# Fp32 sums on four column tiles, layer 1's weight moved into layer 0, two ReLUs a unit on VectorE

## The chip, the core and the metric

One core of a Trainium2 chip runs the whole kernel. The metric is the device time of one launch in microseconds (us). Five engines work side by side and wait for each other on semaphores: TensorE (PE in the profile, its weight loads PEld), VectorE (DVE), ScalarE (ACT), GpSimd (POOL) and SyncE (SP). GpSimd and SyncE mostly issue DMAs here.

## What is computed

`x` is 8192x64, `adj` is 8192x8192 with about 0.2% ones, the entity embeddings `ent` are 8192x64. `ln` is a layer norm over the 64 features.

```python
# layer 0
scores = (x @ W @ a1)[:, None] + (ent @ W @ a2)[None, :]
e = where(adj > 0, where(scores > 0, scores, 0.2 * scores), -9e15)
x1 = ln(x + elu(softmax(e, axis=1) @ ent + x))
# layer 1
a = (adj == 1)
x2 = ln(x1 + concatenate([a @ x1 / a.sum(1), x1], 1) @ weight + bias)   # weight 128x64
```

## The kernel before

**Layer 0.** The items (rows of `adj`) go in 8 blocks of 1024, the entities in 66 tiles of 125. A step handles one tile of entities for one block: 528 steps. Two tiles are a pair. Each block after the first is cut into two units, an opening one of 17 pairs (34 steps, t = 0 to 33) and a closing one of 16 pairs (32 steps); block 0 has four units. A step of tile g is:

- ScalarE writes ReLU(0.8(s + t)) to PSUM (`relu`, L751), for tile g+2 behind `exp(g)`, since two score buffers alternate.
- TensorE adds the mask rows with two bf16 matmuls of 512 columns (`add`, L920).
- ScalarE takes the exponential into one of four `prob` buffers (`exp`, L760).
- TensorE sums over entities (`gather`): features in fp32, two column tiles of 64 columns by 512 items (L930), and the denominator with a block of ones, four column tiles of 32 columns by 256 items (L933). Each fp32 matmul runs as two passes, so a step has 4 + 8 matmul records beside the 2 of `add`.

TensorE's order in step t is `add(g+1)`, `gather(g-1)`; ScalarE's is `exp(g)`, `relu(g+2)`. Around them, at fixed steps of a unit: ScalarE copies the sums of the unit before out of PSUM at t = 1 (`take_sums`, L768, L769), and TensorE waits for it there; TensorE transposes these sums at t = 6 (`turn_sums`), the column minima of the mask at t = 18 (`turn_best`, L891), their parts at t = 21 (`turn_parts`, L897); ScalarE copies the rows out behind `exp` of t = 21 (`take_rows`, L776).

VectorE runs ahead. Its `sweep(q)` turns pair q's adjacency into mask rows (L501), into stored edges (L511) and into running minima (L516), in a ring of 24 pairs; so it starts pair q when pair q-24 has been scored. Behind the last sweep of a unit come `close_best` (L537) and `stats` (L558 to L572), which wait for `turn_best`. At pair 13 of a closing unit it sums up and normalises the block before (`evac`, `weigh`); `add_elu` and `split_x1` follow at pairs 4 and 6 of the next opening unit. `split_x1` makes the fp16 halves `x16` of x1 that layer 1 reads; SyncE stores them and x1 itself (L324, L326).

Behind its last sweep VectorE rereads the adjacency of block 0 for layer 1: 33 conversions, r = 0 to 32 (L683), from four slots that GpSimd fills (L416). GpSimd issues the first of these loads only behind `place_rows` of the last unit, which waits for `take_rows` in the opening unit of block 7. Behind the 33 conversions VectorE clears the first accumulators of layer 1 (L693), for which TensorE waits.

**Layer 1.** For each block 11 groups of 48 matmuls (L985) sum `x16` over the edges, 129 columns each, from edges that SyncE loads back (L291). For block 0 of layer 1, groups 0 to 8 read `x16` of the first seven blocks, and the last two need block 7's. Behind groups 4 and 6 of the next block TensorE transposes `nx` (x1's aggregate beside x1, L997) and multiplies by the 128x64 weight (L1003); `layer1_end` on VectorE normalises and ScalarE stores.

## Time and profile before

| | before |
|---|---|
| median of 3 runs | 1594.37 us (1592.65 to 1597.17) |
| the profiled execution's own time | 1593.53 us |
| its span | 1591.7 us |
| busy in the span: PE, DVE, ACT, POOL | 1472.6, 989.8, 1185.0, 349.1 us |
| granted TensorE clock, mean | 0.969 of full speed |

The span is the time between the first and the last instruction of the profiled execution; 1.8 us of its own time lie around it. A row of a timeline reads: start in us from the span's start, us taken, engine, line, operation, output<-input, shapes, count, and in brackets the idle time of the engine ahead of it with what ended it. Consecutive instructions of one kind are merged into one row. The end of a matmul is modelled, its start is recorded; distances between starts are what counts here.

### The profile page before, as it was taken

How to read it: one execution, taken by the hardware profiler on the slowest of the kernel's cores; microseconds unless marked ns; L12 is line 12 of the kernel's file. 1: busy time of each engine (PE TensorE's matmuls, PEld its weight loads, DVE VectorE, ACT ScalarE, POOL GpSimd, SP SyncE). 2: the span in 40 equal slices, each digit the busy share in tenths (PEclk: the TensorE clock that was granted, in tenths of full speed). 3: DMA queues.
4: the chain of work that ended last, by engine and by line, in shares of the span. 5: the costliest groups of instructions: out<-in, count | busy, mean ns of one | idle time of the engine just before them, and what ended most of it. 6: DMA issues, size and time to landing. Idle time of an engine off the chain costs nothing.

```text
span 1591.7 us, 29889 instructions
## 1 busy us (share of the span) xinstructions
PE 1472.6 (93%) x12272; PEld 560.5 (35%) x12272; DVE 989.8 (62%) x1621; ACT 1185.0 (74%) x1153; POOL 349.1 (22%) x593
## 2 busy tenths in 40 slices
PE   6589879999999999999999999999999999988996
PEld 3122112222222222222222222222222259988996
DVE  7766977676776587757776876686663561223223
ACT  0689779989999999999999999999999940000000
POOL 1211332223232222322232222232212210000000
PEclk9799989999999999999999999999999999999997
DMA  7977999999999999999999999999949979978760
GB/s 193 185 132 143 231 175 205 155 205 193 175 167 220 183 168 186 204 197 149 198 188 207 159 206 190 184 166 219 186 79 162 204 144 335 317 233 292 243 223 21
DMA packets 135137, 303.28 MB, mean 191 GB/s; under 512 B 31809, under 2 KB 31873, under 8 KB 134873
## 3 DMA queue, kind: packets, MB, share of 16 engines
q0 software_dynamic: 79824, 219.58, 76.0%
q1 hardware_dynamic: 52873, 77.59, 15.3%
q10 hardware_dynamic: 2304, 4.20, 0.7%
q8 instruction: 99, 1.62, 0.4%
q14 instruction: 37, 0.30, 0.0%
HBM read 386.84 MB, written 66.91 MB: 285 GB/s over the span
## 4 chain that ended last, share of the span: by engine, by line
issue 37%; ACT 23%; PE 21%; DVE 10%; DMA 8%; POOL 1%; SPq 0%; POOLq 0%; ACTq 0%; DVEq 0%
ACT prob L760 19%; PE ps L930 9%; PE ps L933 5%; PE ps L920 5%; DMA edge<-adj_t 5%; DMA off<-rowst 3%; ACT ps L751 2%; DVE best L516 2%; DVE off L501 1%; DVE off L683 1%; POOL mom L373 1%; DMA ent<-ent_t 1%; DVE edge L511 0%; PE ps L891 0%; DVE best L537 0%
## 5 line engine op out<-in xcount | busy, mean ns | idle before, releaser
L760 ACT ACTIVATE prob<-ps,t_lo 125x1024 f32<-125x1024 f32 x528 | 579.1, 1097 | 54.5 <-PE ps L920 54.5
L751 ACT ACTIVATE ps<-s_bc,t_hi 125x1024 f32<-125x1024 f32 x528 | 590.3, 1118 | 15.9
L930 PE MATMUL ps<-prob,ent 125*64 125x512 f32 x2112 | 578.3, 626 | 17.0 <-ACT denT L769 17.0
L501 DVE TENSOR_SCALAR off<-adjb,code 125x1024 bf16<-125x1024 bf16 x528 | 235.6, 488 | 249.8 <-PE ps L920 244.5
L920 PE MATMUL ps<-off,negrow 128*128 128x512 bf16 x1056 | 324.5, 390 | 38.9 <-DMA off<-rowst 33.1
L933 PE MATMUL ps<-prob,ones 125*32 125x256 f32 x4224 | 340.8, 395 | 0.0
L516 DVE TENSOR_TENSOR best<-best,off 125x2048 bf16<-125x2048 bf16 x264 | 321.5, 1218 | 1.1
L398 POOL DMA_DIRECT2D edges<-edge x214 | 120.3, 562 | 662.1 <-DVE edge L511 652.0
L985 PE MATMUL ps<-adjb,off 125*128 125x129 f16 x4224 | 247.8, 222 | 12.0 <-DVE ps L720 10.1
L985 PEld LDWEIGHTS ps<-adjb,off 125*128 125x128 fp8e4 x4224 | 246.3, 99 | 12.6 <-issue 12.5
L933 PEld LDWEIGHTS ps<-prob,ones 125*32 125x32 f32 x4224 | 83.5, 108 | 436.1 <-issue 436.1
L930 PEld LDWEIGHTS ps<-prob,ent 125*64 125x64 f32 x2112 | 105.4, 136 | 246.7 <-issue 143.2
L369 POOL DMA_DIRECT2D adjb<-adj_t x264 | 146.8, 557 | 85.0 <-DVE off L501 67.5
L511 DVE TENSOR_SCALAR edge<-adjb 128x2048 bf16<-128x2048 bf16 x214 | 146.6, 685 | 9.6 <-DMA edges<-edge 9.6
L920 PEld LDWEIGHTS ps<-off,negrow 128*128 128x128 bf16 x1056 | 63.3, 98 | 249.5 <-ACT ps L751 122.4
L831 ACT COPY prob<-xblk 128x512 f32<-128x512 f32 x8 | 4.9, 618 | 152.5 <-DMA xblk<-x_d 152.5
L373 POOL TENSOR_TENSOR mom<-mom,half 128x8 f32<-128x8 f32 x16 | 28.7, 1792 | 295.1 <-DVE mom L628 286.6
L725 DVE TENSOR_TENSOR ya<-ps,yb 128x512 f32<-128x512 f32 x8 | 5.5, 691 | 135.5 <-PE ps L1003 135.5
L833 ACT COPY prob<-ps 128x1024 f32<-128x1024 f32 x8 | 8.1, 1012 | 108.9 <-PE ps L997 108.9
L683 DVE TENSOR_SCALAR off<-edge 125x2048 fp8e4<-125x2048 bf16 x33 | 40.3, 1227 | 59.7 <-DMA edge<-adj_t 58.1
L387 POOL DMA_DIRECT2D off<-rowst x41 | 27.5, 675 | 80.3 <-ACT rowst L776 80.3
L710 DVE COPY ent<-ps 128x1161 f32<-128x1161 f32 x8 | 10.9, 1369 | 47.4 <-PE ps L985 47.4
(121 smaller groups left out, 519.0 us busy)
## 6 DMA issues: line engine op xcount, KB each, us to landing
adjb<-adj_t POOLq DMA_DIRECT2D x264, 512.0 KB, 13.3
edges<-edge POOLq DMA_DIRECT2D x231, 256.0 KB, 11.2
off<-edges SPq DMA_DIRECT2D x77, 768.0 KB, 5.5
edge<-adj_t POOLq DMA_DIRECT2D x33, 512.0 KB, 9.1
s_bc<-s_row SPq DMA_DIRECT2D x8, 512.0 KB, 8.5
ent<-ent_t SPq DMA_DIRECT2D x1, 2112.0 KB, 8.8
x_d<-x SPq DMA_DIRECT2D x8, 260.0 KB, 23.4
xs<-x_t SPq DMA_DIRECT2D x8, 256.0 KB, 24.4
```

Source lines behind the costliest of these rows:

```text
L369: pool.dma_start(adjb[:, q % SLOTS, :], adj_t[q]).then_inc(adj_ld[q % SLOTS], 16)
L398: pool.dma_start(edges[q].bitcast(FP8), edge[:, e % ESLOTS, :])\
L501: V.tensor_scalar(off[0:J, s + n * IB:s + (n + 1) * IB], a[0:J, n * IB:(n + 1) * IB], 0.0, code[0:J, jt:jt + 1], ALU.is_le, ALU.max).then_ ...
L511: V.tensor_scalar(edge[:, e % ESLOTS, :], a, 1.0, None, ALU.is_equal).then_inc(edge_in, 1)
L516: V.tensor_tensor(best[0:J], best[0:J], off[0:J, s:s + PW], ALU.min).then_inc(best_up, 1)
L683: V.tensor_scalar(edge2[v][0:J, k * PW:(k + 1) * PW], edge[0:J, r % ESLOTS, :], 1.0, None, ALU.is_equal, saturate=False).then_inc(e2_made, 1)
L751: A.activation(score[g % 2][0:J], s_bc[0:J, b % 2, :], ACT.Relu, bias=t_hi[0:J, jt:jt + 1]).then_inc(relu_in, 1)
L760: A.activation(prob[0:J, g % PROBS, :], score[g % 2][0:J], ACT.Exp, bias=t_lo[0:J, jt:jt + 1]).then_inc(prob_in, 1)
L920: ins = M(score[g % 2][:, h * HALF:(h + 1) * HALF], negrow[:, :], off[:, at + h * HALF:at + (h + 1) * HALF], start=False, stop=True, skip_ ...
L930: M(ps[h * F:(h + 1) * F, 4, :], ent[0:J, jt, :], pr[:, h * HALF:(h + 1) * HALF], start=fresh, stop=True, skip_group_check=True)
L933: ins = M(ps[r * COL:(r + 1) * COL, 5, 0:QUART], ones[0:J, 0:COL], pr[:, r * QUART:(r + 1) * QUART], start=fresh, stop=True, skip_group_ch ...
L985: ins = M(agg_ps[n][:, m // 3, (m % 3) * XU:(m % 3 + 1) * XU], edge2[v][0:J, t * IB + m * P:t * IB + (m + 1) * P], x16_all[:, v * GROUP * ...
```

## The change

Four edits.

1. `gather` now makes 12 fp32 matmuls of 32 columns by 256 items (lower features, upper features, ones, each on four column tiles) in place of 2 of 64 by 512 and 4 of 32 by 256.
2. Layer 1's weight is applied in layer 0. (a @ x1 / deg) @ W1 is (a @ (x1 @ W1)) / deg, so x1 is transposed (`turn_x1`, t = 24 of a closing unit, four 128x128 transposes), copied (`copy_x1T`), multiplied by both halves of the weight (`weigh_x1`, t = 28, eight matmuls of 128 columns over 64 rows), and VectorE's `split_yz` makes `x16` of the product and adds the other product and the bias to the stored x1. `split_x1` is gone, and so are L997, L1003 and ScalarE's two copies in layer 1. For block 7 the transposes and the product stand behind groups 5 and 6 of layer 1's first block.
3. VectorE makes the ReLU of steps 3 and 26 of each unit of blocks 1 to 7 (28 in all), `LEAD` = 22 pairs behind its sweep: behind `sweep(q)` those of pair q-22, and ahead of conversion r those of pair r-22 from the end.
4. Fixed steps move: `turn_best` 18 to 20, `turn_parts` 21 to 23, `take_rows` 21 to 24, `item_logits` pair 8 to 6, and `evac` of the last but one unit from r = 24 to r = 14.

```diff
-TURN_BEST, TURN_PARTS, TAKE_ROWS = (6, 18), (4, 21), (3, 21)
+BY_VECTOR = (3, 26)
+TURN_BEST, TURN_PARTS, TAKE_ROWS = (6, 20), (4, 23), (3, 24)
...
+VECTOR = {first_pair(u) * PAIR + t for u in range(U) if UNITS[u][0] for t in BY_VECTOR}
...
             for u in range(U):
                 b = UNITS[u][0]
                 if opens(u) and b >= 2:
-                    store_x1(b - 2)
+                    sp.wait_ge(x1_in, b - 1)
                     load_x(b - 1)
...
+                if closes(u) and b >= 2:
+                    store_x1(b - 2)
...
+            sp.wait_ge(x1_in, BLOCKS - 1)
+            load_x(BLOCKS - 1)
             store_x1(BLOCKS - 2)
-            load_x(BLOCKS - 1)
             sp.wait_ge(x2_clear, 1)
...
+            def copy_x1T(b):
+                dve.wait_ge(x1_T, b + 1)
+                V.tensor_copy(x1T, turn_x).then_inc(x1T_in, 1)
...
+            def split_yz(b):
+                dve.wait_ge(yz_ps, b + 1)
+                V.tensor_copy(pairs(x16[:, :, 0:F]), yz[:, :, :, 0:F]).then_inc(split_step, 1)
+                V.tensor_tensor(pairs(ya[:]), pairs(ya[:]), yz[:, :, :, F:2 * F], ALU.add).then_inc(split_step, 1)
                 dve.wait_ge(split_step, b * 3 + 2)
+                V.tensor_tensor(pairs(yb[:]), yz[:, :, :, 0:F], pairs(x16[:, :, 0:F]), ALU.subtract).then_inc(split_step, 1)
                 dve.wait_ge(split_step, b * 3 + 3)
+                V.tensor_scalar(x16[:, :, F:2 * F], yb[:], LO, None, ALU.mult).then_inc(yz_read, 1)
+                V.tensor_tensor(ya[:], ya[:], over_t(bias_s[:]), ALU.add).then_inc(x16_in, 1)
...
+                    if closes(u) and b >= 2:
+                        if k == 4:
+                            copy_x1T(b - 2)
+                        if k == 7:
+                            split_yz(b - 2)
...
             for r in range(BP):
+                if r < LEAD:
+                    relus_behind(TOTAL + r)
...
-                    split_x1(last - 1)
-                if r == 24:
+                    take_x1(last - 1)
+                if r == 14:
                     evac(U - 2)
+                if r == 20:
+                    copy_x1T(last - 1)
+                if r == 25:
+                    split_yz(last - 1)
...
-                for h in range(2):
-                    M(ps[h * F:(h + 1) * F, 4, :], ent[0:J, jt, :], pr[:, h * HALF:(h + 1) * HALF],
-                      start=fresh, stop=True, skip_group_check=True)
-                for r in range(4):
-                    ins = M(ps[r * COL:(r + 1) * COL, 5, 0:QUART], ones[0:J, 0:COL],
-                            pr[:, r * QUART:(r + 1) * QUART], start=fresh, stop=True, skip_group_check=True)
+                for k in range(3):
+                    side = ent[0:J, jt, k * COL:(k + 1) * COL] if k < 2 else ones[0:J, 0:COL]
+                    for r in range(4):
+                        ins = M(ps[r * COL:(r + 1) * COL, 4 + k // 2, k % 2 * QUART:(k % 2 + 1) * QUART], side,
+                                pr[:, r * QUART:(r + 1) * QUART], start=fresh and k != 1, stop=True,
+                                skip_group_check=True)
...
+                    if closes(u) and UNITS[u][0] >= 1:
+                        if t == 24:
+                            if u + 1 < U:
+                                pe.wait_ge(rowst_in, u + 2)
+                            else:
+                                pe.wait_ge(evac_step, 2 * (U - 1))
+                            turn_x1(UNITS[u][0] - 1)
+                        if t == 28:
+                            weigh_x1(UNITS[u][0] - 1)
...
-            edges_of(0, 0, {}, True)
+            edges_of(0, 0, {5: lambda: turn_x1(BLOCKS - 1), 6: lambda: weigh_x1(BLOCKS - 1)}, True)
```

On VectorE, behind the last sweep of layer 0, the order before is the clearing of a tile, then the conversions with the tail of block 6's work between them:

```order
L572 TENSOR_TENSOR shift<-maxes 128x8
L677 MEMSET adjb 125x65
L683 TENSOR_SCALAR off<-edge 125x2048 x9
L638 SCALAR_TENSOR_TENSOR ya<-ya,yb 128x512
L639 SCALAR_TENSOR_TENSOR ya<-ya,xblk 128x512
```

and this in the changed kernel (L715 is the conversion, L533 a ReLU, written from `s_bc` to PSUM):

```order
L582 TENSOR_TENSOR shift<-maxes 128x8
L707 MEMSET adjb 125x65
L715 TENSOR_SCALAR off<-edge 125x2048 x2
L533 TENSOR_SCALAR ps<-s_bc,t_hi 125x1024
L715 TENSOR_SCALAR off<-edge 125x2048 x5
L533 TENSOR_SCALAR ps<-s_bc,t_hi 125x1024
L715 TENSOR_SCALAR off<-edge 125x2048 x2
```

The first L533, the ReLU of step 26 of block 7's opening unit, now stands behind two conversions. The second is that of step 3 of the closing unit.

Further down VectorE's order before was twelve conversions, a copy, eight conversions and the clearing of layer 1's accumulators:

```order
L652 TENSOR_SCALAR x<-yb 128x8x64
L683 TENSOR_SCALAR off<-edge 125x2048 x12
L587 COPY acc<-ps 128x8x64
L588 COPY acc<-ps 128x8
L683 TENSOR_SCALAR off<-edge 125x2048 x8
L693 MEMSET ps 128x3x387
```

and in the changed kernel:

```order
L533 TENSOR_SCALAR ps<-s_bc,t_hi 125x1024
L715 TENSOR_SCALAR off<-edge 125x2048 x2
L661 COPY yb<-ps 128x512
L715 TENSOR_SCALAR off<-edge 125x2048 x5
L669 CAST x<-ps 128x8x64
L670 TENSOR_TENSOR ya<-ya,ps 128x512
L672 TENSOR_TENSOR yb<-ps,x 128x512
L674 TENSOR_SCALAR x<-yb 128x8x64
L677 TENSOR_TENSOR ya<-ya,bias_s 128x512
L715 TENSOR_SCALAR off<-edge 125x2048 x7
L729 MEMSET ps 128x3x387
```

The ReLU of step 26 of the last unit stands ahead of 14 of the 33 conversions, and `split_yz` of block 6 (L669 to L677) ahead of the last seven.

On TensorE, the end of layer 0 and the start of layer 1 in the changed kernel (L936 and L938 turn the last sums, L1045 is L985 of before, L946 `turn_x1`, L956 `weigh_x1`):

```order
L936 MATMUL ps<-ident,accT 128x4x32 x4
L938 MATMUL ps<-ident,denT 128x128 x2
L1045 MATMUL ps<-adjb,off 128x129 x288
L946 MATMUL ps<-ident,ya 128x128 x4
L1045 MATMUL ps<-adjb,off 128x129 x48
L956 MATMUL ps<-wt_s,yb 128x128 x8
L1045 MATMUL ps<-adjb,off 128x129 x192
```

Before, the 528 matmuls of that block stood in one piece; now the transposes and the product of block 7 stand in it.

## Rows read from the trace of the kernel before

**Rows 1.** The page's costliest groups: busy us, mean ns, idle before; one DMA issue, to landing.

```profile
L760 ACT ACTIVATE prob<-ps,t_lo 125x1024 f32<-125x1024 f32 x528 | 579.1, 1097 | 54.5 <-PE ps L920 54.5
...
x_d<-ya SPq DMA_DIRECT2D x8, 256.0 KB, 25.5
```

**Rows 2.** Timeline of ACT: the first exponentials of blocks 2 and 7.

```profile
391.03 1.10 ACT L760 ACTIVATE prob<-ps,t_lo 125x1024 f32<-125x1024 f32 x1
...
1142.19 1.10 ACT L760 ACTIVATE prob<-ps,t_lo 125x1024 f32<-125x1024 f32 x1
```

**Rows 3.** Timeline of PE around 800 us, one step pass by pass.

```profile
799.69 0.65 PE L930 MATMUL ps<-prob,ent 125*64 125x512 f32 x2
...
800.17 0.60 PE L930 MATMUL ps<-prob,ent 125*64 125x512 f32 x2
800.70 0.42 PE L933 MATMUL ps<-prob,ones 125*32 125x256 f32 x4
...
800.94 0.40 PE L933 MATMUL ps<-prob,ones 125*32 125x256 f32 x4
801.27 0.39 PE L920 MATMUL ps<-off,negrow 128*128 128x512 bf16 x1
...
801.81 0.65 PE L930 MATMUL ps<-prob,ent 125*64 125x512 f32 x2
```

**Rows 4.** Timeline at t = 1 of block 5's opening unit.

```profile
847.11 1.08 PE L930 MATMUL ps<-prob,ent 125*64 125x512 f32 x4 [1.17 <-ACT denT L769]
```

**Rows 5.** Timeline at t = 18 to 26 of the same unit.

```profile
885.29 0.61 PE L891 MATMUL ps<-ident,best 125*128 125x125 bf16 x8 [1.97 <-DVE best L537]
...
896.73 1.22 DVE L516 TENSOR_TENSOR best<-best,off 125x2048 bf16<-125x2048 bf16 x1
...
898.93 1.10 ACT L760 ACTIVATE prob<-ps,t_lo 125x1024 f32<-125x1024 f32 x1
...
900.06 1.12 ACT L751 ACTIVATE ps<-s_bc,t_hi 125x1024 f32<-125x1024 f32 x1
...
901.12 1.10 ACT L760 ACTIVATE prob<-ps,t_lo 125x1024 f32<-125x1024 f32 x1
```

**Rows 6.** The end of layer 0: rows copied, first reloads, the ReLU of step 26.

```profile
1193.27 1.00 ACT L776 COPY rowst<-ps 3x1024 bf16<-3x1024 bf16 x1 [0.83 <-PE ps L897]
...
1195.83 2.23 POOL L416 DMA_DIRECT2D edge<-adj_t  x4
...
1200.72 1.12 ACT L751 ACTIVATE ps<-s_bc,t_hi 125x1024 f32<-125x1024 f32 x1
```

**Rows 7.** VectorE's conversions: the first and the last of 33, with what follows.

```profile
1208.58 1.23 DVE L683 TENSOR_SCALAR off<-edge 125x2048 fp8e4<-125x2048 bf16 x1 [20.46 <-DMA edge<-adj_t]
...
1294.56 1.23 DVE L683 TENSOR_SCALAR off<-edge 125x2048 fp8e4<-125x2048 bf16 x1 [1.56 <-DMA edge<-adj_t]
1296.03 1.03 DVE L693 MEMSET ps<- 128x1161 f32 x1 [0.24 <-issue]
```

**Rows 8.** The border: last exponentials, x1 of block 7, its store and reload.

```profile
1287.89 2.10 ACT L760 ACTIVATE prob<-ps,t_lo 125x1024 f32<-125x1024 f32 x2
...
1310.25 0.69 DVE L646 TENSOR_TENSOR ya<-ya,mom 128x512 f32<-128x512 f32 x1 [1.79 <-POOL mom L373]
...
1312.62 0.39 SPq L324 DMA_DIRECT2D x_d<-x  x1
...
1317.32 1.07 SPq L350 DMA_DIRECT2D adjb<-x_d  x2
```

**Rows 9.** Layer 1 on PE: block 0, and one block's transposes and products.

```profile
1297.20:1328.84 31.64, 31.64 (x529) 31.64 (x530) 12.68 (x24) 1.25 (x2) 1.67 (x1) 0.95 0.55 149
...
1342.47 1.04 PE L997 MATMUL ps<-ident,prob 128*128 128x128 f32 x8
...
1421.37 1.95 PE L1003 MATMUL ps<-wt_s,prob 128*128 128x64 f32 x16
```

**Rows 10.** Layer 1's last block, at its end.

```profile
1581.52 0.69 DVE L725 TENSOR_TENSOR ya<-ps,yb 128x512 f32<-128x512 f32 x1 [5.06 <-PE ps L1003]
```

More of the change, by code:

```diff
@@ L36 @@
 WARM = 10
-LEAD = 21
+LEAD = 22
 PROBS = 4
@@ L241, in gnn_program @@
         agg_free = sem("agg_free")
-        nx_ld = sem("nx_ld")
-        nx_in = sem("nx_in")
-        nx_x_in = sem("nx_x_in")
-        nx_T = sem("nx_T")
-        nxT_in = sem("nxT_in")
-        y_ps = sem("y_ps")
+        x1_in = sem("x1_in")
+        x1_T = sem("x1_T")
+        x1T_in = sem("x1T_in")
+        yz_ps = sem("yz_ps")
+        yz_read = sem("yz_read")
+        z_ld = sem("z_ld")
         fin_step = sem("fin_step")
@@ L307, in _ @@
             load_xs(1)
-            sp.dma_start(wt_s[:], wt1).then_inc(ld_1, 16)
+            for h in range(2):
+                sp.dma_start(wt_s[h * F:(h + 1) * F, :].rearrange("f (k o) -> f k o", k=2),
+                             wt1.rearrange("(k f) o -> f k o", k=2)).then_inc(ld_1, 16)
             sp.dma_start(bias_s[:], bias1.to_broadcast([P, F])).then_inc(ld_1, 16)
@@ L657, in _ @@
                 for k in range(n):
-                    if opens(u) and b >= 2 and k == 8:
+                    if opens(u) and b >= 2 and k == 6:
                         item_logits(b)
@@ L698, in _ @@
             add_elu(last)
-            split_x1(last)
+            take_x1(last)
+            copy_x1T(last)
+            split_yz(last)
             FIN = 10
@@ L717, in layer1_end @@
                                             ALU.mult, ALU.add))
[L718 removed]
                 V.memset(agg_ps[n], 0.0).then_inc(agg_free, 1)
[L722 to L725 removed]
+                step(V.tensor_tensor(ya[:], ya[:], over_f(mom[:, 0, :]), ALU.mult))
+                dve.wait_ge(z_ld, b * 16 + 16)
+                step(V.tensor_tensor(ya[:], ya[:], xblk[:], ALU.add))
                 norm(step, b + BLOCKS)
@@ L828, in layer1 @@
                 act.dma_start(xblk[:].rearrange("p t f -> p (t f)"), whole(x1_d[bass.ds(b, 1)]))\
-                    .then_inc(nx_ld, 16)
-                act.wait_ge(nx_ld, b * 16 + 16)
-                A.copy(nx[:, :, F:2 * F], xblk[:]).then_inc(nx_x_in, 1)
-                act.wait_ge(nx_T, b + 1)
-                A.copy(nxT, turn.rearrange("p t w -> p (t w)")).then_inc(nxT_in, 1)
+                    .then_inc(z_ld, 16)
             act.wait_ge(x1_st, 16 * BLOCKS)
@@ L909, in turn_sums, with turn_x1, weigh_x1 @@
                 ins.then_inc(acc_T, 1)
+            def turn_x1(b):
+                pe.wait_ge(x1_in, b + 1)
+                flat = ya[:, :, :].rearrange("p t f -> p (t f)")
+                for n in range(HT):
+                    ins = nc.tensor.transpose(turn_x[:, n * P:(n + 1) * P], flat[:, n * P:(n + 1) * P], ident[:, :])
+                ins.then_inc(x1_T, 1)
+            def weigh_x1(b):
+                pe.wait_ge(x1T_in, b + 1)
+                if b == 0:
+                    pe.wait_ge(ld_1, 48)
+                for t in range(IT):
+                    n, h = divmod(t, 2)
+                    ins = M(yz[:, n, h, :], x1T[h * F:(h + 1) * F, n * P:(n + 1) * P], wt_s[h * F:(h + 1) * F, :],
+                            start=True, stop=True)
+                ins.then_inc(yz_ps, 1)
             def add(g):
@@ L953, in _ @@
                             pe.wait_ge(srows_in, UNITS[u][0] + 2)
+                        if opens(u) and UNITS[u][0] >= 2:
+                            pe.wait_ge(yz_read, UNITS[u][0] - 1)
                         turn_sums(u - 1)
@@ L991, in edges_of @@
                         then[v]()
-            def turn_nx(b):
-                pe.wait_ge(nx_in, b + 1)
-                pe.wait_ge(nx_x_in, b + 1)
-                for m in range(IT):
-                    ins = nc.tensor.transpose(turn[:, m, :], nx[:, m, :], ident[:, :])
-                ins.then_inc(nx_T, 1)
-            def apply_weight(b):
-                pe.wait_ge(nxT_in, b + 1)
-                for m in range(IT):
-                    ins = M(ps[:, 6, m * F:(m + 1) * F], nxT[:, m * P:(m + 1) * P], wt_s[:, :],
-                            start=True, stop=True)
-                ins.then_inc(y_ps, 1)
-            def behind(b):
-                return {4: lambda: turn_nx(b), 6: lambda: apply_weight(b)}
-            edges_of(0, 0, {}, True)
-            with pe.Fori(0, BLOCKS // 2 - 1) as two:
-                edges_of(two * 2 + 1, 1, behind(two * 2))
-                edges_of(two * 2 + 2, 0, behind(two * 2 + 1))
-            edges_of(BLOCKS - 1, 1, behind(BLOCKS - 2))
-            turn_nx(BLOCKS - 1)
-            apply_weight(BLOCKS - 1)
+            edges_of(0, 0, {5: lambda: turn_x1(BLOCKS - 1), 6: lambda: weigh_x1(BLOCKS - 1)}, True)
+            with pe.Fori(0, BLOCKS // 2 - 1) as two:
+                edges_of(two * 2 + 1, 1, {})
+                edges_of(two * 2 + 2, 0, {})
+            edges_of(BLOCKS - 1, 1, {})
 def kernel(x, adj, L0_gnn_entity_embs, L0_gnn_W, L0_gnn_a, L1_gnn_weight, L1_gnn_bias):
```

39 lines of the change are left out of this document (17 added, 22 removed).

## Prediction

> **What bounds the kernel now.** I read the page's groups first: ScalarE's exponentials idle only 54.5 us in all for TensorE [rows 1], so ScalarE is nearly always at work in layer 0. The timeline of an undisturbed stretch then gives the pace: exponential to exponential 2.19 us, of which the exponential takes 1.10 and the ReLU 1.12, slightly overlapped [rows 5]. TensorE alone would take 801.81 - 799.69 = 2.12 us for a step [rows 3]. So ScalarE sets the pace of layer 0, and TensorE is 3% behind it. Five blocks take (1142.19 - 391.03) / 5 = 150.2 us each [rows 2]; 66 x 2.19 = 144.5 of that is bare pace and 5.7 are fixed places: copies and waits, such as TensorE's 1.17 us for the copied sums [rows 4] and its 1.97 us for VectorE's minima at t = 18 [rows 5]. In layer 1 TensorE bounds: it is busy in all of the first block's 31.64 us [rows 9]. Between the two layers VectorE's 33 conversions end last: they run at (1294.56 - 1208.58) / 32 = 2.69 us each, waiting for their loads, and layer 1 starts behind them [rows 7].
>
> **Edit 1, the sums.** The two passes of the ones begin 0.24 us apart, and 0.33 passes from the second to the mask matmul; for the features the distances are 0.48 and 0.53; the mask takes 801.81 - 801.27 = 0.54 [rows 3]. If six waves of four short matmuls follow each other as two do now, a step is 5 x 0.24 + 0.33 + 0.54 = 2.07 us, 0.05 less. Bounds: 2.12 - 0.15 at best (no cost at the border of features and ones, and passes a little closer), and 3 x 0.57 + 0.54 = 2.25 if every group pays what the ones pay from their start to the mask. I take 2.07, nearest to the rows. ScalarE's 2.19 covers it, so by itself it brings nothing but a quicker recovery behind a stall.
>
> The feature passes give way to the ones at a cost of 0.53 - 0.48 = 0.05 us [rows 3]. The Trainium skill (TensorEngine Tiling (Array Packing), Key Properties) says that changing the tiling mode drains the array, and one of three such changes goes; the trace agrees and prices it at that. The Trainium skill (the same title, Instruction Overhead) also speaks against the edit: some 60 cycles for each matmul. With twelve more passes a step, an estimate by the Trainium skill's page is 12 x 25 ns = 0.3 us more, a step of 2.4 us. No row shows such a charge here: passes on different column tiles are merged in one row of four within 0.42 us.
>
> **Edit 3, ReLUs by VectorE.** Four a block spare ScalarE 4 x 1.10 = 4.4 us. VectorE needs for one between 1.03 us (its clearing of a similar PSUM tile [rows 7]) and some 1.4; I take 1.15. Its idle time hides that, if it comes in time. At t = 26 it now ends its sweep at 896.73 + 1.22 = 897.95, and the ReLU is due at 900.06 [rows 5]: 2.1 us to spare. With `turn_best` two steps (4.4 us) later, `stats` and three sweeps come later by as much: 2.3 us late in an opening unit, of which TensorE's own slack takes about 1.2. At t = 3 it is in time, by the same look.
>
> **A steady block, summed on ScalarE.** 144.5 - 4.4 = 140.1. Copies that stay: sums 0.9 twice, rows 1.0 twice, elu 0.4: 4.2. Waits for TensorE, which stand on its order: late ReLU at t = 26 of the opening unit 1.1; at t = 24 of the closing unit TensorE waits for the copy of the rows and then makes four transposes (half of L997's 1.04 [rows 9]), 1.1; at t = 28 sixteen passes like those of L1003 take 1.95 [rows 9], 1.5 after slack; smaller ones at t = 1, 6, 20 and 23 together 1.0. Sum 149.0, against 150.2. Stores of x1 are now issued within VectorE's closing unit, 26 us before `weigh` needs their buffers, and take 25.5 us to land [rows 1]: VectorE is held some 4 us, which the later `turn_best` covers; without that cover it is 2 to 4 us a block. Five blocks bring -6 us, blocks 0 and 1 about -1 (VectorE is barely ahead in block 1).
>
> **Block 7.** Here the order decides. The ReLU of step 26 of the opening unit stands on VectorE behind conversions 0 and 1. These need reloads that GpSimd issues behind `place_rows`, which waits for `take_rows`, now behind the exponential of t = 24. Before, that copy ended at 1194.27, the loads were issued at 1195.83, and the first conversion began at 1208.58 [rows 6, 7], 14.3 us behind the copy. The ReLU is then done at 14.3 + 2.7 + 1.2 + 1.2 = 19.4 us behind it. TensorE wants it about 1.7 us behind (before, it was made by ScalarE at 1200.72, well ahead of the first conversion [rows 6, 7]). TensorE, and then ScalarE, stand still for 17.5 us. After such a stop the clock is granted at half for a while: in layer 1's first block it averaged 0.95 over 31.64 us [rows 9], so 3.2 us at half, a loss of 1.6. Spared stalls and ReLUs give 3.6 back: +15.5.
>
> **The border.** The last ReLU of VectorE waits for the exponential of t = 24 of the last unit, 15 us before layer 0's last one ends, and 14 conversions stand behind it. Four find their data in the four slots (1.23 each), ten follow at 2.69: 31.8, with the ReLU and what of `split_yz` isn't hidden 36. So the clearing of the accumulators comes 36 - 15 = 21 us behind the last exponential, against 1296.03 - 1289.99 = 6.0 before [rows 7, 8]: +15. SyncE is late next: `store_x1` of block 6 now waits for conversion 25, and all reloads of `x16` stand behind it on its queue; they overlap the last conversions and hold the first groups by perhaps 3.
>
> **Block 7's x1.** From the clearing on it is ready at 1310.94 - 1296.03 = 14.9 us [rows 8]. TensorE takes it up only behind group 5 (at 19), the products behind group 6 end at 24.3, five operations of VectorE at 27.7; before, the store went at 1312.62, 16.6 [rows 8]. The reload follows 4.7 later [rows 8] and lands some 4 to 5 after; group 9 can start at 37 where TensorE is ready at 30. 7 us of waiting, 2.4 of added matmuls, the rest for a fallen clock: +12.
>
> **Layer 1.** Seven blocks lose L997 and L1003, 1.04 + 1.95 less the modelled ends, 2.65 each [rows 9]: -18.6. In the last block VectorE's wait of 5.06 us for the product [rows 10] goes: -5.0.
>
> **Sum:** -7 + 15.5 + 15 + 3 + 12 - 23.6 = +14.9. The profiled execution's own 1593.5 lies 0.9 under the median of the runs, which the forecast ignores: 1593.5 + 14.9 = 1608.4, say 1608.
>
> **Rivals.** A, the other side: the steady blocks fall to ScalarE's own 140.1 + 4.2 and about 1.5 of waits, 145.8, since TensorE's quicker step absorbs the fixed places. Six blocks then bring 3.2 x 6 = 19 more: 1589. It decides from about 2.5 us a block. For it: TensorE has 0.12 a step to catch up with. Against: four places of TensorE grow, and t = 24, 26 and 28 follow too closely for it. 0.2. B, between them: half of that, or the reloads for conversions come sooner since layer 0's loads have ended: 1594 to 1598. 0.12. C: the short waves don't chain, a step takes 2.25 and TensorE is the bound: (2.25 - 2.07) x 66 = 12 a block less 4 of slack, over 7 blocks +56: 1664. Its chance is 0.08. The Trainium skill (TensorEngine Tiling (Array Packing), Instruction Overhead), with its charge for each matmul, would end on this side too. D, that VectorE's ReLUs free nothing because it is always late: 4.4 x 5 more, 1630; the 2.1 us of slack speak against it, within the forecast's own range.
>
> **Numbers.** The forecast (with D) has 0.6. A measurement tells 0.3%, about 5 us, from no change. Faster 0.2 (A), within 0.12 (B), slower 0.68. The steady blocks are worth +-2 us each, the stall +-2, the border +-5; the range 1580 to 1632 takes in A and D and leaves out C and both tails.
>
> **What the profile will show.** Right: starts of short passes 0.24 apart and 2.07 a step where TensorE is busy; blocks 2 to 6 near 149; at step 26 of block 7's opening unit one idle time of TensorE of about 17 us, ended by VectorE's ReLU; the clearing of the accumulators about 20 us behind the last exponential; a wait of some 7 us before group 9 in layer 1's first block; 30 us for later blocks of layer 1. The prediction is wrong if blocks are under 146.5, if that idle time is missing, or if a step is over 2.15.

## The result, and the profile after

The changed kernel takes 1586.9 us (median of 8 runs, 1584.2 to 1589.6) where the kernel before takes 1595.0 (8 runs, 1592.7 to 1600.4): a ratio of 0.9949, 95% interval 0.9935 to 0.9964, so 0.5% faster. The forecast was 1608 and slower. The range held the time; the side was wrong, and a rival with a chance of 0.2 had both side and size.

The page after, its first lines and the groups that answer to [rows 1]:

```profile
span 1584.9 us, 42248 instructions
...
L794 ACT ACTIVATE prob<-ps,t_lo 125x1024 f32<-125x1024 f32 x528 | 580.7, 1100 | 75.5 <-PE ps L969 74.8
...
x_d<-x SPq DMA_DIRECT2D x8, 260.0 KB, 19.8
```

The exponentials idle more for TensorE than before, 74.8 us against 54.5 [rows 1]. This looks like a loss; where it lies matters more than how much it is. The first exponentials of blocks 2 and 7, ACT's timeline of the changed kernel:

```profile
385.68 1.10 ACT L794 ACTIVATE prob<-ps,t_lo 125x1024 f32<-125x1024 f32 x1
...
1116.27 1.10 ACT L794 ACTIVATE prob<-ps,t_lo 125x1024 f32<-125x1024 f32 x1
```

Five blocks take 730.6 us where they took 751.2 [rows 2]: 146.1 each and not 150.2. Block 2 begins 5.4 us earlier. The gain of the change lies there. Two views of ACT's groups in just these five blocks say what became of it, first before, then after (busy us, mean ns, idle before):

```profile
L751 ACT ACTIVATE ps<-s_bc,t_hi 125x1024 f32<-125x1024 f32 x331 | 370.1, 1118 | 10.1
L760 ACT ACTIVATE prob<-ps,t_lo 125x1024 f32<-125x1024 f32 x331 | 362.9, 1096 | 8.7 <-PE ps L920 8.7
L776 ACT COPY rowst<-ps 3x1024 bf16<-3x1024 bf16 x10 | 10.0, 1001 | 3.9 <-PE ps L897 3.9
```

```profile
L794 ACT ACTIVATE prob<-ps,t_lo 125x1024 f32<-125x1024 f32 x330 | 363.0, 1100 | 11.6 <-PE ps L969 11.0
L785 ACT ACTIVATE ps<-s_bc,t_hi 125x1024 f32<-125x1024 f32 x311 | 347.6, 1118 | 10.1
L810 ACT COPY rowst<-ps 3x1024 bf16<-3x1024 bf16 x10 | 9.8, 984 | 0.0
```

Twenty ReLUs went, 22.5 us of their own time; ScalarE's busy time in all fell by 19.7 us (728.5 to 708.8), since a ReLU overlaps its neighbours a little. The waits behind TensorE were 8.7 + 3.9 = 12.6 us in five blocks and are 11.6. That the two are alike doesn't say that the ReLUs brought the whole 20.6 us: numbers 1 and 3 below show that other edits emptied the waits, and the ReLUs filled them again.

Block 7 and the border cost it back. After, the stretch from the copied rows to the end of the stop, and on to the clearing (timelines of all engines):

```profile
1169.32 0.99 ACT L810 COPY rowst<-ps 3x1024 bf16<-3x1024 bf16 x1
...
1184.67 1.23 DVE L715 TENSOR_SCALAR off<-edge 125x2048 fp8e4<-125x2048 bf16 x1 [21.40 <-DMA edge<-adj_t]
...
1188.27 1.28 DVE L533 TENSOR_SCALAR ps<-s_bc,t_hi 125x1024 f32<-125x1024 f32 x1
...
1190.01 0.63 PE L969 MATMUL ps<-off,negrow 128*128 128x512 bf16 x1 [19.52 <-DVE ps L533]
...
1190.68 1.11 ACT L794 ACTIVATE prob<-ps,t_lo 125x1024 f32<-125x1024 f32 x1 [17.84 <-PE ps L969]
...
1262.51 1.29 DVE L533 TENSOR_SCALAR ps<-s_bc,t_hi 125x1024 f32<-125x1024 f32 x1 [18.05 <-ACT prob L794]
...
1275.44 1.12 ACT L794 ACTIVATE prob<-ps,t_lo 125x1024 f32<-125x1024 f32 x1 [0.64 <-PE ps L969]
...
1298.62 1.03 DVE L729 MEMSET ps<- 128x1161 f32 x1 [0.24 <-issue]
```

ScalarE stands still for 17.84 us behind one ReLU that VectorE makes only after two conversions, the first of which waits 21.40 us for its reload. The last ReLU of VectorE, at 1262.51, has waited 18.05 us for an exponential of ScalarE, with 14 conversions queued behind it. From the last exponential's end, 1276.56, to the clearing it is 22.1 us, against 6.0 [rows 7, 8]. So the last exponential is 13.4 us earlier than before, and the clearing 2.6 later. Behind it, from the clearing to the end, 1584.9 - 1298.6 = 286.3 against 1591.7 - 1296.0 = 295.7. Layer 1, PE's timeline after, with the first block's wait and a later border of two blocks:

```profile
1334.34 10.84 PE L1045 MATMUL ps<-adjb,off 125*128 125x129 f16 x139 [6.86 <-DMA adjb<-x_d]
...
1406.72 1.68 PE L1045 MATMUL ps<-adjb,off 125*128 125x129 f16 x14 [3.98 <-DVE ps L756]
```

The bill against the sum of the forecast, in us. The first four rows are differences of the starts above; the last two divide the 9.4 behind the clearing at the first instruction of layer 1's block 1 (43.9 behind the clearing, before 32.8). Rows are rounded one by one, the sum is that of the unrounded ones.

| stretch | forecast | measured |
|---|---|---|
| blocks 0 and 1 | -1 | -5.4 |
| blocks 2 to 6 | -6 | -20.6 |
| block 7 | +15.5 | +12.5 |
| last exponential to clearing | +15 | +16.0 |
| clearing to layer 1's block 1 | +15 (12 + 3) | +11.1 |
| rest of layer 1 | -23.6 | -20.5 |
| sum | +14.9 | -6.8 |

### The profile page after: what moved, and what is told of

The parts are those of the page before. It is cut to its first block, busy times and chain, and to the rows that moved or that the text cites. A ratio compares the mean times of both kernels' runs of the same rounds, so it can differ in the third digit from the quotient of the medians.

```text
span 1584.9 us, 42248 instructions
## 1 busy us (share of the span) xinstructions
PE 1340.7 (85%) x18313; PEld 724.7 (46%) x18576; DVE 1036.5 (65%) x1665; ACT 1144.0 (72%) x1109; POOL 357.6 (23%) x593
## 3 DMA queue, kind: packets, MB, share of 16 engines
q0 software_dynamic: 79824, 219.58, 74.8%
## 4 chain that ended last, share of the span: by engine, by line
issue 32%; ACT 26%; PE 24%; DMA 9%; DVE 7%; POOL 1%; SPq 0%; POOLq 0%; DVEq 0%; ACTq 0%
ACT prob L794 18%; PE ps L981 16%; ACT ps L785 6%; PE ps L969 5%; DMA edges<-edge 3%; DMA edge<-adj_t 3%; DVE best L526 2%; DMA off<-rowst 2%; PE ps L1045 1%; DVE off L511 1%; DVE ps L533 1%; ACT rowst L810 1%; PE ps L987 1%; DMA ent<-ent_t 1%; POOL off L397 0%
## 5 line engine op out<-in xcount | busy, mean ns | idle before, releaser
L794 ACT ACTIVATE prob<-ps,t_lo 125x1024 f32<-125x1024 f32 x528 | 580.7, 1100 | 75.5 <-PE ps L969 74.8
L981 PE MATMUL ps<-prob,ent 125*32 125x256 f32 x8448 | 573.0, 389 | 14.7 <-ACT denT L803 14.7
L785 ACT ACTIVATE ps<-s_bc,t_hi 125x1024 f32<-125x1024 f32 x500 | 558.8, 1118 | 15.8
L969 PE MATMUL ps<-off,negrow 128*128 128x512 bf16 x793 | 264.2, 388 | 145.7 <-DVE ps L533 38.4
L981 PEld LDWEIGHTS ps<-prob,ent 125*32 125x32 f32 x8448 | 222.2, 110 | 337.7 <-issue 187.5
L981 PE MATMUL ps<-prob,ones 125*32 125x256 f32 x4224 | 328.8, 383 | 1.9 <-issue 1.9
L1045 PE MATMUL ps<-adjb,off 125*128 125x129 f16 x4224 | 251.4, 224 | 36.1 <-DVE ps L729 18.4
L1045 PEld LDWEIGHTS ps<-adjb,off 125*128 125x128 fp8e4 x4224 | 250.1, 100 | 37.4 <-issue 30.2
L521 DVE TENSOR_SCALAR edge<-adjb 128x2048 bf16<-128x2048 bf16 x214 | 147.2, 688 | 112.4 <-DMA edges<-edge 112.2
L981 PEld LDWEIGHTS ps<-prob,ones 125*32 125x32 f32 x4224 | 138.6, 111 | 95.4 <-issue 6.2
L379 POOL DMA_DIRECT2D adjb<-adj_t x264 | 148.2, 562 | 82.7 <-DVE off L511 66.4
L715 DVE TENSOR_SCALAR off<-edge 125x2048 fp8e4<-125x2048 bf16 x33 | 39.9, 1225 | 51.9 <-DMA edge<-adj_t 51.9
L533 DVE TENSOR_SCALAR ps<-s_bc,t_hi 125x1024 f32<-125x1024 f32 x28 | 35.8, 1279 | 36.9 <-ACT prob L794 36.8
L568 DVE TENSOR_REDUCE top<-ps 128x8 bf16<-128x1000 bf16 x18 | 21.6, 1199 | 34.5 <-PE ps L921 34.4
L426 POOL DMA_DIRECT2D edge<-adj_t x33 | 20.9, 637 | 90.6 <-DVE off L715 87.8
## 6 DMA issues: line engine op xcount, KB each, us to landing
adjb<-adj_t POOLq DMA_DIRECT2D x264, 512.0 KB, 15.7
x_d<-x SPq DMA_DIRECT2D x8, 260.0 KB, 19.8
```

Source lines behind the costliest of these rows:

```text
L379: pool.dma_start(adjb[:, q % SLOTS, :], adj_t[q]).then_inc(adj_ld[q % SLOTS], 16)
L521: V.tensor_scalar(edge[:, e % ESLOTS, :], a, 1.0, None, ALU.is_equal).then_inc(edge_in, 1)
L533: V.tensor_scalar(score[g % 2][0:J], s_bc[0:J, b % 2, :], t_hi[0:J, jt:jt + 1], 0.0, ALU.add, ALU.max).then_inc(vrelu_in, 1)
L715: V.tensor_scalar(edge2[v][0:J, k * PW:(k + 1) * PW], edge[0:J, r % ESLOTS, :], 1.0, None, ALU.is_equal, saturate=False).then_inc(e2_made, 1)
L785: A.activation(score[g % 2][0:J], s_bc[0:J, b % 2, :], ACT.Relu, bias=t_hi[0:J, jt:jt + 1]).then_inc(relu_in, 1)
L794: A.activation(prob[0:J, g % PROBS, :], score[g % 2][0:J], ACT.Exp, bias=t_lo[0:J, jt:jt + 1]).then_inc(prob_in, 1)
```

## The experiments

Theories: **S**, that short waves follow each other more closely than taken, and that places of TensorE are free up to a slack of about 1 us, so that steady blocks keep what ScalarE saves; **F**, that the fixed places cost what the forecast said, and something else (the places of the copies, say) brought the gain. For block 7 and the border: that VectorE's last two ReLUs cause them.

**1. The sums alone.** The kernel before with the twelve matmuls of the new sums (shortened here; the transposes of the sums follow their new place in PSUM):

```diff
-for h in range(2):   M(ps[h * F:(h + 1) * F, 4, :], ent[0:J, jt, :], ...)
-for r in range(4):   M(ps[r * COL:(r + 1) * COL, 5, 0:QUART], ones[0:J, 0:COL], ...)
+for k in range(3):
+    for r in range(4):  M(ps[r * COL:(r + 1) * COL, 4 + k // 2, ...], side, ...)
```

> The kernel before with edit 1 alone (three groups of four short matmuls). Theory N (what was mis-sized is the distance of the waves: 0.216 us once the first of a step has passed, so a TensorE step of 1.97 us in place of the forecast 2.07): a busy step of TensorE is 1.97 us, and since ScalarE still sets the pace at 2.18, the five blocks 2 to 6 fall only from 150.2 to about 149.5 each and the whole by 3 to 6 us, to about 1589. Rival R1 (the short step brings nothing, the gain of the blocks comes from VectorE's ReLUs alone): within 1 us of before. Rival C of the prediction (groups pay the ones' full distance): 2.25 a step and 40 us slower.

Measured: 1583.7 us, ratio 0.9925 (0.9897 to 0.9954), 11 us less than before, and 3 us less than the whole change. Blocks 2 to 6 take 148.45 each. The expected 3 to 6 us were too few, as the forecast's nothing was. ACT's groups in these five blocks, in that kernel:

```profile
L761 ACT ACTIVATE prob<-ps,t_lo 125x1024 f32<-125x1024 f32 x330 | 361.6, 1096 | 3.0 <-PE ps L921 3.0
L777 ACT COPY rowst<-ps 3x1024 bf16<-3x1024 bf16 x10 | 9.9, 992 | 1.6 <-PE ps L898 1.6
```

The waits fall from 12.6 us to 4.6. ScalarE's pace did cover TensorE's step, as forecast; what was not in the forecast's sum is that the quicker step empties the waits of the places that follow each other closely. "Brings nothing but a quicker recovery" was worth 1.8 us a block. Some 0.6 of that is the clock: before, blocks 2 and 4 take 151.2 us with the granted clock at 0.50 to 0.51 for 3.4 us behind a wait (433.9 to 437.3 and 734.3 to 737.7), blocks 3, 5 and 6 take 149.5 to 149.6 without such a fall, and with the sums alone none of the five has it.

**2. The change with the old sums.** The same hunk, with the transposes that belong to it, taken back in the change.

> The changed kernel with edit 1 undone (features on two column tiles of 64 columns). Theory N: TensorE's step is 2.12 again, its slack against ScalarE regrows by 0.07 a step and no longer takes up the transposes, the product and the late ReLUs: the blocks go back from 146 to 149 or 150, the whole to about 1605. Rival R1 (the ReLUs alone carry the gain): blocks stay at 146, the whole within 2 us of the changed kernel.

Measured: 1596.3 us, 1.001 (0.9992 to 1.0027). Blocks 2 to 6 take 147.9 where the change has 146.1, and the exponentials wait 18.8 us in them, not 11.6. So the sums are worth some 9 us within the change, about as much as alone, and without them it brings nothing. This lies between what was expected of the two sides, 1605 with 149 or 150 a block, and no change with 146. By stretch, the clearing comes 13.4 us later than in the change, but what lies behind it is 4.6 us shorter (281.7 for 286.3), for which the edit gives no reason. Around the two stops of layer 1 the clock is at its lower level for 10.2 us there and for 17.0 in the change; that can account for some 3 of the 4.6.

**3. No ReLU by VectorE.**

```diff
-VECTOR = {first_pair(u) * PAIR + t for u in range(U) if UNITS[u][0] for t in BY_VECTOR}
+VECTOR = {first_pair(u) * PAIR + t for u in range(U) for t in BY_VECTOR if False}
```

> The changed kernel with edit 3 undone (no ReLU by VectorE). Both theories: the blocks go up by 3 to 4 us each to about 149; the stop of 18 us at step 26 of block 7's opening unit goes, and the accumulators are cleared about 7 us behind the last exponential in place of 22. Sum: 6 blocks x 3.5 up, 18 and 15 down: about 1573. Rival R3 (the stop and the late clearing come from slow reloads, whoever makes the ReLU): both stay and the whole is near 1606.

Measured: 1569.3 us, 0.9835 (0.9805 to 0.9864). The third edit, as made, costs 17.7 us. By stretch: blocks 2 to 6 take 147.9 without it, so it brings 1.8 each, 9 in all (3 to 4 each were expected); block 1 takes 150.1 and not 155.6 (5.5); block 7 takes 143.3 from its first exponential to its last and not 159.2 (15.9). `copy_x1T` (L661) and the clearing in this kernel, DVE's timeline:

```profile
1250.52 0.69 DVE L661 COPY yb<-ps 128x512 f32<-128x512 f32 x1 [5.83 <-PE ps L946]
...
1281.07 1.03 DVE L729 MEMSET ps<- 128x1161 f32 x1 [0.24 <-issue]
```

and its last two exponentials, ACT's timeline:

```profile
1263.02 2.33 ACT L794 ACTIVATE prob<-ps,t_lo 125x1024 f32<-125x1024 f32 x2
```

The border is 1281.07 - 1265.35 = 15.7 us here, though VectorE makes no ReLU; about 7 were expected. So taking the ReLU away gives back only 22.1 - 15.7 = 6.4 of the 16 us that the border grew. What holds the rest, numbers 6, 8 and 9 look for; one wait is shown above, 5.83 us of `copy_x1T` for the transposes of step 24. Lost at the ends: 5.5 + 15.9 + 6.4 = 27.8; brought in the middle: 9.

**4. ReLUs in blocks 1 to 6.** `VECTOR` as in the change, with `if 1 <= UNITS[u][0] < BLOCKS - 1`.

> The changed kernel with VectorE's ReLUs in blocks 1 to 6 alone, ScalarE makes block 7's four. The mechanism of block 7 as predicted (the ReLU queued behind conversions 0 and 1, and the last one ahead of 14 conversions): both waits go, the blocks 2 to 6 stay at 146, the clearing comes 25 us earlier, the whole 25 to 27 us under the changed kernel, about 1560. Rival R3 (reloads are slow anyway): no more than 4 us.

Measured: 1568.8 us, 0.9833 (0.9804 to 0.9861), the same as without any, where 1560 was expected. What blocks 2 to 6 gain, block 1 loses for the most part: it takes 155.8 where number 3 has 150.1. Block 7 takes 143.3: its stop is gone, as with number 3. The clearing comes 18.6 us earlier than in the change, not 25: the border is still 1280.03 - 1263.42 = 16.6.

**5. ReLUs in blocks 2 to 6.** As 4, with `2 <=`.

> The changed kernel with VectorE's ReLUs in blocks 2 to 6 alone. The kernel with them in 1 to 6 ran at 1568.8 with block 1 at 155.8, the one without any at 1569.3 with block 1 at 150.1. Theory: in block 1 VectorE is not ahead, and a ReLU queued behind its sweeps holds ScalarE; without those four, block 1 is 150 and the whole 1563. Rival: block 1's loss comes from something else in it (the fp8 edges of its first 17 pairs), and blocks 2 to 6 gain nothing in the whole: 1569 again.

Measured: 1561.3 us, 0.9793 (0.9763 to 0.9822), 8 us less than number 3. Block 1 takes 150.4, and blocks 2 to 6 take 145.7. In block 1 of the changed kernel the closing unit's ReLU of step 3 comes late:

```profile
313.84 0.69 DVE L656 TENSOR_TENSOR ya<-ya,mom 128x512 f32<-128x512 f32 x1 [7.11 <-POOL mom L383]
...
316.98 1.27 DVE L533 TENSOR_SCALAR ps<-s_bc,t_hi 125x1024 f32<-125x1024 f32 x1
...
319.39 1.11 ACT L794 ACTIVATE prob<-ps,t_lo 125x1024 f32<-125x1024 f32 x1 [6.38 <-PE ps L969]
```

VectorE itself waits 7.11 us for GpSimd's power, then has one sweep's operations before the ReLU, and ScalarE stands for 6.38 us. The forecast looked at step 3 in a steady block, where VectorE is ahead; that it is barely ahead in block 1 it said, but took no price from it.

**6. The places alone.** The kernel before, with three numbers of the change:

```diff
-TURN_BEST, TURN_PARTS, TAKE_ROWS = (6, 18), (4, 21), (3, 21)
+TURN_BEST, TURN_PARTS, TAKE_ROWS = (6, 20), (4, 23), (3, 24)
```

> The kernel before with the moved places alone (turn_best 20, turn_parts 23, take_rows 24; LEAD has no use there). Theory: the waits at t = 18 and 21 go, blocks 2 to 6 fall from 150.2 to about 148, and the reloads for the conversions start up to 6 us later against the end of layer 0, so that the accumulators are cleared 12 to 15 us behind the last exponential in place of 6; whole 1585 to 1588. Rival (the places only matter for VectorE's ReLUs): blocks stay at 150, whole 1595 to 1600.

Measured: 1589.0 us, 0.9958 (0.9939 to 0.9977), 7 us less than before in the medians, 1595.9 and 1589.0 (its profiled execution, at 1594.4, was one of the slowest of ten). Blocks 2 to 6 take 148.2, with 2.9 us of waits in five blocks. The border, in this kernel's timelines of ACT and DVE:

```profile
1278.13 2.10 ACT L760 ACTIVATE prob<-ps,t_lo 125x1024 f32<-125x1024 f32 x2
```

```profile
1295.52 1.03 DVE L693 MEMSET ps<- 128x1161 f32 x1 [0.24 <-issue]
```

1295.52 - 1280.23 = 15.3 us, from 6.0, by three numbers alone. Counted from block 7's first exponential (1135.95 here, 1142.19 before), the rows' copy ends 3.0 us later and the first conversion begins 3.1 later: three steps are more than that, but the steps ahead are quicker. The clearing comes 5.7 us later, and the last exponential ends 3.5 earlier: 9.3 together. That late reloads do it is the reading of this chain; the three numbers were not moved one by one. It shows that the places are enough for a border of 15.3, not that they are what holds it in the changed kernel, where other waits stand beside them (number 8).

**7. Weight and places.** The change without its sums and without its ReLUs.

> The changed kernel without edits 1 and 3: the weight in layer 0 and the moved places alone. If the edits add, this is the kernel without ReLUs (1569.3) plus what edit 1 was worth in the changed kernel (9.4): 1578 to 1580, with blocks at about 149.5. Rival: the longer step makes TensorE fall behind only where VectorE makes ReLUs, so without them edit 1 is worth 2 to 3 us at most: 1572.

Measured: 1571.8 us, 0.9865 (0.9828 to 0.9903). The edits do not add, as the rival had it: the sums bring 11.2 us alone, 9.4 within the change, and 2.6 on top of this kernel (the difference to number 3). Its waits were 5.3 us in five blocks, of which the sums can take at most that. In blocks 2 to 6 alone the three figures are 8.9, 8.6 and 4.6 us. The smaller total here has a second part: behind the clearing this kernel is 4.5 us shorter than number 3, again with less time at the lower clock around layer 1's stops, 6.8 us for 13.6.

Block 1 takes 150.9 here, against 159.2 before, 158.2 with the sums alone and 159.3 with the places alone. So what quickens block 1 is the move of the weight with the places that came with it (`item_logits`, `evac`), not the sums.

**8. A better placing.** From the change: ReLUs in blocks 2 to 6 and at step 3 of block 7's opening unit; the first four reloads ahead of `place_rows` on GpSimd; block 7's `turn_x1` and `weigh_x1` one group earlier in layer 1.

```diff
-            place_rows(U - 1)
             for r in range(BP):
+                if r == ESLOTS:
+                    place_rows(U - 1)
                 if r < ESLOTS:
...
-{5: lambda: turn_x1(BLOCKS - 1), 6: lambda: weigh_x1(BLOCKS - 1)}
+{4: lambda: turn_x1(BLOCKS - 1), 5: lambda: weigh_x1(BLOCKS - 1)}
```

> A version to beat both: VectorE's ReLUs in blocks 2 to 6 and step 3 of block 7's opening unit, the reloads of the first four conversions issued ahead of place_rows of the last unit, and block 7's transposes and product behind groups 4 and 5 of layer 1's first block in place of 5 and 6. Against the run with ReLUs in 2 to 6: clearing of the accumulators up to 6 us earlier, the border chain 2.7 us shorter, one ReLU 0.4. If all add: 1554. If the DMAs of the conversions are limited by their rate and not by their start: 1560.

Measured: 1555.5 us, 0.9758 (0.9728 to 0.9788). The first conversion begins at 1157.6 where it began at 1184.7, and yet the border is still 1269.15 - 1253.46 = 15.7, and the clearing comes 1.5 us earlier than in number 5, not 6. Of the 4.3 us between their profiled executions, 3.7 lie between the clearing and layer 1's block 1, where the wait for block 7's x1 fell from 7.2 to 4.1 us. That the total came out near the 1554 expected is luck in part. Its timelines of ACT and DVE:

```profile
1251.13 2.33 ACT L796 ACTIVATE prob<-ps,t_lo 125x1024 f32<-125x1024 f32 x2
```

```profile
1238.62 0.69 DVE L663 COPY yb<-ps 128x512 f32<-128x512 f32 x1 [16.14 <-PE ps L948]
...
1269.15 1.03 DVE L731 MEMSET ps<- 128x1161 f32 x1 [0.24 <-issue]
```

The COPY is `copy_x1T` of block 6. It stands behind conversion 20 and waits 16.14 us for the transposes of step 24 in the last unit (L948), where it waited 5.83 in number 3. The 12 conversions that follow, and `split_yz` among them, can't start earlier, however soon their data is there. A second wait lay behind the first.

**9. And the last unit's x1 earlier.** Number 8, with

```diff
-                        if t == 24:
+                        if t == (24 if u + 1 < U else 14):
...
-                        if t == 28:
+                        if t == (28 if u + 1 < U else 18):
...
-                if r == 20:
+                if r == 17:
                     copy_x1T(last - 1)
-                if r == 25:
+                if r == 21:
                     split_yz(last - 1)
```

> The best version so far (1555.5) with block 6's transposes and product moved to t = 14 and 18 of the last unit, and VectorE's copy and split to conversions 17 and 21. In that version conversion 16 begins at 1211 and conversion 24 at 1243, since the copy behind conversion 20 waits for t = 24 of the last unit. Theory: the wait goes, conversions run at 2.6 us each, the accumulators are cleared some 8 to 10 us earlier (from 1269 to about 1260), the whole about 1547. Rival: the conversions are held by their loads, which the loads of x16 then slow down as before: 1553 to 1556.

Measured: **1546.0 us**, 0.9703 (0.9690 to 0.9717), the quickest of all, 3.0% under the kernel before. Its last exponential ends at 1253.47; its clearing, DVE's timeline:

```profile
1258.85 1.03 DVE L731 MEMSET ps<- 128x1161 f32 x1 [0.24 <-issue]
```

The border is 1258.85 - 1253.47 = 5.4 us. Against number 8 the last exponentials stand where they stood and the clearing is 10.3 earlier, which is the 9.5 us of the total. The border is back under the 6.0 of the kernel before, with the rows still copied at t = 24: this wait held it at 15.7 with early reloads (number 8), late reloads at 15.3 without this wait (number 6). The changed kernel with late reloads and x1 early was not run.

**10. The product made twice.** The change, with the sixteen passes of L956 made a second time:

```diff
-                for t in range(IT):
+                for t in (*range(IT), *range(IT)):
```

> The changed kernel with the product with the weight made twice at t = 28 (the same values into the same place). One product takes TensorE 1.1 us and costs ScalarE 0.2 at that step. Theory S (TensorE has 0.9 us of slack there, and only what is over it is paid): the second costs the full 1.1 us a block, 7 x 1.1 = 8 us, the whole 1594 to 1595. Rival (TensorE's slack is larger, up to 2 us, since its step is 0.2 shorter): 0 to 0.3 a block, within 2 us of the changed kernel.

Measured: 1594.2 us, ratio to before 1.000 (0.9987 to 1.0012), 7.3 us over the changed kernel. PE and ACT at step 28 of a closing unit, in that kernel:

```profile
819.23 1.10 ACT L794 ACTIVATE prob<-ps,t_lo 125x1024 f32<-125x1024 f32 x1
...
819.89 2.06 PE L956 MATMUL ps<-wt_s,yb 64*128 64x128 f32 x32
822.52 1.12 ACT L794 ACTIVATE prob<-ps,t_lo 125x1024 f32<-125x1024 f32 x1 [1.05 <-PE ps L969]
```

and a step 28 of the changed kernel:

```profile
959.82 1.09 ACT L794 ACTIVATE prob<-ps,t_lo 125x1024 f32<-125x1024 f32 x1
...
960.47 1.16 PE L956 MATMUL ps<-wt_s,yb 64*128 64x128 f32 x16
...
962.21 1.12 ACT L794 ACTIVATE prob<-ps,t_lo 125x1024 f32<-125x1024 f32 x1
```

The second product lasts 2.06 - 1.16 = 0.9 us and is paid in full: the step goes from 2.39 to 3.29. Eight products, that of block 7 among them, make 7.2 us of the 7.3. The first one, 1.16 us, costs ScalarE only 2.39 - 2.19 = 0.2. So TensorE has 0.9 to 1.0 us of slack at this step, and only what exceeds it is paid. That is the second half of S.

## Why the prediction was wrong, point by point

**The step that failed is the sum of a steady block**, "149.0, against 150.2". Its term for waits was four of TensorE's places, 1.1 + 1.1 + 1.5 + 1.0 = 4.7 us a block. Measured it is 11.6 / 5 = 2.3, and 1.4 to 1.9 in the three blocks whose clock doesn't fall. (ScalarE's own part, 140.1 + 4.2, leaves 1.8.) The term has two errors, both on TensorE's side. Number 2 sizes them: with TensorE's old step of 2.12 us the blocks take 147.9, already 1.1 under the forecast, by the places; the quicker waves bring the other 1.8.

*The waves.* A step where TensorE is busy, pass by pass, PE's timeline of the changed kernel (answers to [rows 3]):

```profile
874.25 0.64 PE L981 MATMUL ps<-prob,ent 125*32 125x256 f32 x8
874.49 0.61 PE L981 MATMUL ps<-prob,ent 125*32 125x256 f32 x8
874.71 0.61 PE L981 MATMUL ps<-prob,ent 125*32 125x256 f32 x8
874.92 0.40 PE L981 MATMUL ps<-prob,ent 125*32 125x256 f32 x4
875.14 0.40 PE L981 MATMUL ps<-prob,ones 125*32 125x256 f32 x4
875.35 0.40 PE L981 MATMUL ps<-prob,ones 125*32 125x256 f32 x4
875.69 0.39 PE L969 MATMUL ps<-off,negrow 128*128 128x512 bf16 x1
...
876.22 0.42 PE L981 MATMUL ps<-prob,ent 125*32 125x256 f32 x4
```

Only the first distance is 0.24 us; the others are 0.21 to 0.22. The 0.24 of [rows 3] was the distance of the first wave behind a change of tiling, of which the ones had no second to compare it with. A step is 876.22 - 874.25 = 1.97 us and not 2.07, 0.15 under the step before. The Trainium skill (TensorEngine Tiling (Array Packing), Key Properties) says that a change of tiling mode drains the array; the trace agrees so far as the distances beside a change are the longer ones, by 0.02 to 0.03 us for the wave behind it and by 0.12 for the passes ahead of the mask (0.34 against 0.22). No run takes the drain apart from other causes.

The Trainium skill (the same title, Instruction Overhead) charges every matmul some 60 cycles. Twelve more passes a step made the step 0.15 us shorter, so no such charge shows in this kernel; the forecast was right to leave it.

*The places.* Sixteen passes were priced with L1003, 1.95 us [rows 9]. In the new form, on 64 rows, they take 1.16. And waits on one place were counted as if they stood alone. The late ReLU of the opening unit (t = 26), DVE's, ACT's and PE's timelines after:

```profile
876.56 0.98 ACT L810 COPY rowst<-ps 3x1024 bf16<-3x1024 bf16 x1
...
878.35 1.28 DVE L533 TENSOR_SCALAR ps<-s_bc,t_hi 125x1024 f32<-125x1024 f32 x1
878.46 0.61 ACT L825 ACTIVATE yb<-yb 128x512 f32<-128x512 f32 x1
...
879.91 0.38 PE L969 MATMUL ps<-off,negrow 128*128 128x512 bf16 x1 [2.19 <-DVE ps L533]
...
880.33 1.12 ACT L794 ACTIVATE prob<-ps,t_lo 125x1024 f32<-125x1024 f32 x1 [0.25 <-PE ps L969]
```

TensorE waits 2.19 us, so the ReLU is indeed late. But ScalarE spends that time on copies that it has to make anyway, and idles 0.25, where 1.1 was in the sum. At step 3 of the closing unit, priced at nothing, it idles 0.55 to 0.58 in blocks 3 and 4. The places shared their cover: a copy hides a wait, and the sum charged both. The one place priced rightly is t = 24 of the closing unit:

```profile
952.11 0.66 PE L946 MATMUL ps<-ident,ya 128*128 128x128 f32 x4 [1.85 <-ACT rowst L810]
...
953.23 1.12 ACT L794 ACTIVATE prob<-ps,t_lo 125x1024 f32<-125x1024 f32 x1 [1.18 <-PE ps L969]
```

1.18 against the 1.1 forecast.

**Rival A was right**: blocks at 146.1 for its 145.8, the total 1586.9 for its 1589, and by its mechanism, TensorE's quicker step absorbing fixed places (numbers 1, 2 and 10). That its total fits so well is luck in part: it kept the forecast's other terms, whose errors below are of 1 to 4.4 us and cancel in part. It was given 0.2 because four places of TensorE grow; I had not asked how far ScalarE's waits could grow at all from 12.6 us in five blocks.

**A ReLU by VectorE** takes 1.28 us, not 1.15. Four a block are 4.5 us of ScalarE's instructions, of which 1.8 (number 3) to 2.2 (number 5) a block reach the end. From number 3 to the change ScalarE's busy time falls by 727.5 - 708.8 = 18.7 us in five blocks, 3.7 a block and not the forecast's 4.4, since instructions overlap; the waits rise from 1.9 us to 11.6, which takes 1.9 a block back. So the forecast was right that ReLUs on VectorE bring waits of TensorE, and priced these waits too high.

**Blocks 0 and 1**: they brought 4.4 us more than forecast, in spite of 6.4 us lost at step 3 of block 1, which was not in it. Most of it is block 1's gain from the move of the weight and its places, 8.3 us in number 7; the sums alone bring it 1.0.

**Block 7**: the stop was forecast at 17.5 us and is 17.84, by the chain forecast: rows' copy, reloads, two conversions, ReLU. Numbers 3 and 4 show that it goes with the ReLU. Behind it the clock averaged 0.72 over 6 us, some 3.4 us at half for the 3.2 forecast. The steps around it gained more, which makes +12.5 out of +15.5.

**The border**: +16.0 for +15. The chain from the last ReLU on is as forecast: 1298.62 - 1262.51 = 36.1 us to the clearing for its 36. But behind it lie two more waits. Without the ReLU 15.7 us are left (number 3); late reloads alone made 15.3 of the border before (number 6); with early reloads the wait of `copy_x1T` makes 15.7 (number 8), and with all three gone it is 5.4 (number 9). The forecast's working counted conversions from the ReLU and never asked where they would end without it. Of a number that comes out right this way little can be carried over.

**Block 7's x1**: the wait before group 9 is 6.86 us for the 7 forecast. The chain costs 11.1 for 12 + 3: 6.9 of waiting, 1.5 of added matmuls (2.4 were forecast), and the rest a clock of 0.50 over the 5.9 us behind the wait. The 3 for `x16` didn't come: TensorE has no stop in this block ahead of the 6.86. That stores of x1 would hold `weigh` didn't come about in a way that a run here isolates; they land after 19.8 us.

**Layer 1**: 20.5 for 23.6. From start to start, blocks 1 and 6 lose 2.65 and 2.67 us, as forecast. Blocks 2 and 4, ahead of TensorE's two stops, lose 4.0 and 3.5, since the stops are shorter; blocks 3 and 5, behind them, lose nothing (34.40 to 34.73, 34.24 to 34.47), since the clock stays low for longer, 17.0 us for 10.2. The last block loses 8.2 for 7.7.

## What to carry to other kernels

Where one engine sets the pace and a second needs only 3% less for a step, a few per cent off the second's step are worth a good deal at the places where it has extra work. Before pricing new waits, read what the bounding engine waits in all, in the steady stretch alone: 12.6 us in five blocks is a measured scale for any forecast of them. Where a wait is priced, ask what would hold the same engine without it: at the border of this kernel three waits lay one behind the other. Taking the first away brought it from 22.1 us to 15.7, the second nothing, the third 10.3 us. And work that is moved to an engine "with idle time" is to be checked in each stage of the program, not the steady one: the same edit brought 9 us in the middle blocks and lost 28 at the ends.
